# Gate banks handed over one at a time, two down products ahead of the turned norm, and beta behind the third rate, in a two-layer gated transformer block

### What is the reference?

```python
# layer 0: softmax attention with 8 heads, then a ternary ("bitlinear") feed-forward
x = x + tanh(g_xattn[0]) * L0_xattn(layernorm(x), ctx, ctx, gamma)
x = x + tanh(g_ffn[0]) * L0_ffn(layernorm(x), w1, w2)      # 256 -> 1024 (gelu) -> 256, both inputs rounded
# layer 1: a decayed state summary per sequence, added, normed, scaled by gamma, shifted by beta
x = x + tanh(g_xattn[1]) * (layernorm(layernorm(x) + summary) * gamma + beta)
h = layernorm(x)
logits = h @ Wg.T; the best 2 of 8 experts; rw = their weights
for k in range(2):
    x1 = h @ W1.T + lora(A1, B1, expert k)                  # 256 -> 896
    x3 = h @ W3.T + lora(A3, B3, expert k)
    x2 = silu(x1) * x3
    out += (x2 @ W2.T + lora(A2, B2, expert k)) * rw[k]     # 896 -> 256
x = x + tanh(g_ffn[1]) * out
```

### What was edited?

The first of the two products of `first` and `second` waits for silu, and only the second product for the gate. `turn_z` comes behind `down(0)` and `down(1)`, `route` right behind it, `down(2)` and `down(3)` behind the route. On GpSimd the addition of beta goes behind the third `rstd`. Ahead of the steps, the next to last `add` goes behind the rounding of the hidden rows of chunk 0, the last one into the first step, and the low half of B3 behind the routing.

```diff
--- before.py
+++ after.py
@@ -800,6 +800,8 @@
             def step(c, e, g):
                 if c is not None:
                     need(pool, "spread", c, 6)
+                    if c == 0:
+                        add(TILES // 2 - 1)
                     weigh(c, 0)
                 for s in range(1, FT):
                     if e is not None and s <= 4:
@@ -821,10 +823,10 @@
                 if c is not None:
                     weigh(c, 2 * FT - 1)
                 if e is not None:
+                    rstd(e, "mv3", "rstd3", 4)
                     need(pool, "xm", e, 1)
                     nc.gpsimd.tensor_tensor(xchunk4(e), xchunk4(e), t["beta"][:, :].unsqueeze(1).to_broadcast([P, CT, D]),
                                             ALU.add).then_inc(sem("xb"), 1)
-                    rstd(e, "mv3", "rstd3", 4)
                     rstd(e, "mv4", "rstd4", 5, shift=True)
 
                     need(pool, "gap", e, 1)
@@ -839,21 +841,20 @@
             begin_rate(1)
             gain(LAST - 1)
             begin_rounded(1)
-            add(LAST - 1)
             for j in range(CT):
                 hidden_rounded(0, j)
             need(pool, "ssq", 0, 4)
             nc.gpsimd.tensor_tensor(sm[:, 9, :], sm[:, 8, :], powers[:, 1, :], ALU.pow).then_inc(sem("norm2"), 1)
+            add(LAST - 1)
             rstd(0, "mv2", "rstd2", 1, shift=True)
             gain(LAST)
+            rstd(0, "mv3", "rstd3", 4)
             need(pool, "xm", 0, 1)
             nc.gpsimd.tensor_tensor(xchunk4(0), xchunk4(0), t["beta"][:, :].unsqueeze(1).to_broadcast([P, CT, D]),
                                     ALU.add).then_inc(sem("xb"), 1)
-            rstd(0, "mv3", "rstd3", 4)
             rstd(0, "mv4", "rstd4", 5, shift=True)
             need(pool, "gap", 0, 1)
             nc.gpsimd.tensor_tensor(sm[:, 12, :], powers[:, 2, :], sm[:, 11, :], ALU.pow).then_inc(sem("exp_gap"), 1)
-            add(LAST)
             run(step)
 
         @block.scalar
@@ -1315,9 +1316,9 @@
             summary_out(1)
             low_half("B1")
             x_low(0)
-            low_half("B3")
             top_two(0)
             routing_turned(0)
+            low_half("B3")
             low_half("B2")
 
             def step(c, e, g):
@@ -1405,9 +1406,9 @@
                 if f < 2:
                     need(pe, "a_lo", c, 2 * f + 2)
                     need(pe, "p_read", c, 0)
-                else:
-                    need(pe, "gated", c, AT[f - 2, 1] + 1)
                 for w, wt in enumerate(("W1", "W3")):
+                    if f >= 2:
+                        need(pe, ("silu", "gated")[w], c, AT[f - 2, 1] + 1)
                     out = X[:, 2 * (f % 2) + w, :]
                     fs = slice(f * P, (f + 1) * P)
                     products(out, [((t[wt + "_hi"][:, k, fs], t[wt + "_lo"][:, k, fs]),
@@ -1424,8 +1425,8 @@
 
                 if f == 0:
                     need(pe, "a_masked", c, 8)
-                need(pe, "gated", c, AT[f, 0] + 1)
                 for w in range(2):
+                    need(pe, ("silu", "gated")[w], c, AT[f, 0] + 1)
                     for k in range(2):
                         last = lora(w, k, f, 1, X[:, 2 * (f % 2) + w, :], k == 1)
                 last.then_inc(sem("fd"), 1)
@@ -1571,19 +1572,18 @@
                         for q in range(3):
                             back(c, q, fs)
                     back(c, 3, range(FT))
+                if c is not None:
+                    down(c, 0)
+                    down(c, 1)
                 if e is not None:
                     turn_z(e)
-                if c is not None:
-                    down(c, 0)
                 if e is not None:
                     route(e)
                 if c is not None:
-                    down(c, 1)
                     down(c, 2)
+                    down(c, 3)
                 if e is not None:
                     turn_routing(e)
-                if c is not None:
-                    down(c, 3)
                 for k in range(3):
                     if e is not None:
                         spread(e, (2 * k, 2 * k + 1))
```

### Where does the old version spend its time?

The page is one execution under the profiler, slowest core; times in us unless marked ns, Lnnn a source line. Parts: engine busy times, 40 slices in busy tenths (PEclk is TensorE's granted clock), DMA queues, the critical chain, the costliest instruction groups (busy, mean ns, idle before and its releaser), DMA issues.

```text
span 1358.6 us, 24311 instructions
## 1 busy us (share of the span) xinstructions
PE 1195.9 (88%) x8873; PEld 579.7 (43%) x8948; DVE 985.8 (73%) x1808; ACT 735.3 (54%) x1254; POOL 631.6 (46%) x880
## 2 busy tenths in 40 slices
PE   1787988888887699999999989989989998999988
PEld 0232333333333445464454454445546445445435
DVE  6896889988887786865865775785685686567434
ACT  1386888888886466247336526534623733642220
POOL 6454676766444336605614632642550561453241
PEclk9998999999998789999999999999999999999999
DMA  6668776777644200000000000000000000000000
GB/s 174 165 177 211 204 215 201 204 199 182 183 114 172 89 13 17 1 16 5 12 17 1 17 0 17 16 1 16 17 1 17 1 16 16 1 17 1 16 0 16
DMA packets 73789, 93.73 MB, mean 69 GB/s; under 512 B 12103, under 2 KB 50504, under 8 KB 73416
## 3 DMA queue, kind: packets, MB, share of 16 engines
q1 hardware_dynamic: 72662, 89.55, 23.2%
q10 hardware_dynamic: 1010, 2.63, 0.7%
HBM read 60.70 MB, written 30.41 MB: 67 GB/s over the span
## 4 chain that ended last, share of the span: by engine, by line
PE 51%; DVE 15%; DMA 12%; POOL 8%; issue 5%; SPq 4%; ACT 4%; DVEq 0%; POOLq 0%; ACTq 0%
PE bank L1392 40%; DMA parts_scratch<-second 10%; DVE neg_max L426 5%; DMA area<-parts_scratch 2%; DVE main L1033 2%; SPq L165 2%; DVE st L1022 2%; POOL sm L757 2%; PE bank L463 2%; POOL main L773 2%; POOL main L779 1%; ACT main L869 1%; PE bank L1483 1%; POOL x L825 1%; PE bank L1500 1%
## 5 line engine op out<-in xcount | busy, mean ns | idle before, releaser
L1392 PE MATMUL bank<-main,area 128*128 128x512 bf16 x1985 | 448.0, 379 | 8.3 <-DVE main L1040 6.7
L426 DVE TENSOR_REDUCE neg_max<-bank 128x4 f32<-128x1024 f32 x256 | 299.0, 1212 | 42.3 <-PE bank L468 41.8
L377 ACT ACTIVATE main<-bank 128x512 f32<-128x512 f32 x512 | 280.4, 603 | 62.3 <-PE bank L463 58.7
L1392 PEld LDWEIGHTS bank<-main,area 128*128 128x128 bf16 x2016 | 195.7, 98 | 239.5 <-issue 10.0
L463 PE MATMUL bank<-area 50*128 50x256 bf16 x1024 | 176.0, 279 | 50.5 <-DVE neg_max L426 20.7
L1392 PE MATMUL bank<-second,area 128*128 128x512 bf16 x823 | 190.6, 382 | 23.9 <-DVE main L1033 22.5
L468 PE MATMUL bank<-area 48*128 48x256 bf16 x1024 | 175.7, 291 | 37.8 <-DMA area<-parts_scratch 21.9
L768 POOL TENSOR_TENSOR main<-main,second 128x512 f32<-128x512 f32 x56 | 72.6, 1297 | 250.7 <-issue 150.7
L869 ACT ACTIVATE main<-bank 128x512 f32<-128x512 f32 x112 | 66.7, 596 | 225.3 <-PE bank L1392 225.3
L1033 DVE TENSOR_TENSOR main<-main,bank 128x512 f32<-128x512 f32 x112 | 77.0, 687 | 132.9 <-ACT main L869 131.5
L497 PE MATMUL bank<-main,area 128*32 128x256 f32 x2048 | 167.7, 401 | 0.3 <-ACT main L377 0.3
(11 more groups left out here) (175 smaller groups left out, 1591.0 us busy)
## 6 DMA issues: line engine op xcount, KB each, us to landing
area<-parts_scratch SPq DMA_DIRECT2D x128, 192.0 KB
parts_scratch<-second SPq DMA_DIRECT2D x32, 384.0 KB, 5.2
pv_scratch<-second SPq DMA_DIRECT2D x32, 256.0 KB
parts_scratch<-second SPq DMA_DIRECT2D x32, 128.0 KB, 7.3
area<-in_values_dram SPq DMA_DIRECT2D x16, 256.0 KB, 5.8
area<-pv_scratch SPq DMA_DIRECT2D x16, 256.0 KB
area<-inverse_scratch SPq DMA_DIRECT2D x16, 256.0 KB
h<-summaries SPq DMA_DIRECT2D x32, 128.0 KB
```

The source lines that it names most:

```text
L377: nc.scalar.activation(probs[:, i % PROBS, :, :].rearrange("p a q -> p (a q)"), s2[:, place_of_head[i] % 3, :], ACT.Exp, scale=SCALE).then ...
L426: nc.vector.tensor_reduce(neg_max[:, T % 2, :, h, :], s1[:, 2 * (n % 2):2 * (n % 2) + 2, :].rearrange("p b (m l) -> p b m l", m=2), AX.X, ...
L1392: last = mm(out, lhs[a], rhs[b], start=start and i == k == 0, stop=stop and 3 * i + k == n - 1, skip_group_check=True)
```

### How fast was the old version?

| | |
|---|---|
| median of three runs | 1359.91 us |
| profiled execution: own time, span | 1360.38 us, 1358.6 us |
| TensorE matmul busy | 1195.9 us (88%) |
| VectorE busy | 985.8 us (73%) |
| ScalarE busy | 735.3 us (54%) |
| GpSimd busy | 631.6 us (46%) |
| chain that ended last, by engine | TensorE 51%, VectorE 15%, DMA 12%, GpSimd 8%, issue 5% |

### What happened to the run time?

Change in run time: -1.5%.

The changed kernel takes 1339.42 us, the median of four runs (1334.02 to 1343.67 us), beside 1359.59 us of the kernel before. The ratio is 0.985 (95% interval 0.9814 to 0.9887): 1.5% faster, some 20 us.

A forecast was written before the change was run, and what follows sets the result against it. The prediction took TensorE to set the token stage's end. Gates 10.5 and 3.7 us, order 5.6, beta 2, prologue 4.5 less 2.5 came to about 24 us, less 2 for new waits: 1338 us, range 1328 to 1349.

The forecast's parts named there:

- The gates: Token stage, TensorE: about 0.75 us saved per gate wait, two a chunk for seven chunks (10.5 us), 3.7 us in the last.
- the third wait: The gate wait behind 761 us in a chunk: not counted, as VectorE's chain sets the pace and the saving turns up later.
- The new order: Two down products cover the turned norm's 2.6 us wait; new waits 1.2 and 0.6 us; gain 0.8 us a chunk, 5.6 us.
- the moved beta: Beta's GpSimd addition behind the third rate frees a VectorE subtraction but may hit the block's products: 0.3 us a chunk, 2 us.
- The prediction's own way to a loss: VectorE's chain sets the period, moved beta stalls it 1 us a chunk, prologue loses 2.5 us: about 1367 us; slower 0.04.
- the 2 us taken off for new waits: A deduction of 2 us for new waits from the summed gain of about 24 us.
- the prologue: Ahead of the steps: hidden rows stop waiting behind a DMA-bound addition, 4.5 us; last addition and B3's low half give back 2.5 us.
- The predicted 22 us: Whole kernel: the gain left from about 24 us of summed terms after 2 us off for new waits; forecast 1338 us.

### Why was the prediction right in its time, and wrong in some of its steps?

**The main cause.** The change saves time because TensorE waits less at two handovers of a step: between 600 and 1340 us its wait for the gate fell from 20.9 to 4.9 us and its wait for the turned norm from 15.8 us to nothing. The first is the gate: the two products that refill a pair of banks were held until silu (0.61 us) and the gate product (0.70 us) had both ended, and now only silu stands ahead of the first. Made alone in the kernel before, this took a step at full clock from 109.86 to 108.40 us and gave a ratio of 0.9904 (0.9866 to 0.9942), 10 us by the medians and 13 us by the ratio; taken out of the changed kernel it left a ratio of 0.9938 in place of 0.985. The second is the turned norm, the transposes of the normed rows: two products of the way down, down(0) and down(1), ahead of them cover a wait of 2.6 us and leave waits of 1.1 and 0.5 us for two later results. That takes the step from 108.40 to 107.36 us (an estimate: 109.03 us, measured with the new order and beta where it was, less 1.67 us of lower clock). With the old order put back the changed kernel took 1355.63 us, a ratio of 0.9959.

Taking out the gates costs 12 us and taking out the order 15 us, each with some 6 us of uncertainty, where the whole is 20 us. The 15 us hold more than the order: with beta's addition moved, the old order makes TensorE wait 4.6 us for the norm and leave the wait at the lower clock, where it waits 2.6 us with beta unmoved. The gates themselves do not lengthen that wait.

**The gates: right, in size too.** The prediction counted two waits of 0.75 us in each of seven steps, 10.5 us, and 3.7 us in the last chunk, and left the third wait out because VectorE's chain sets the pace behind it. The gates alone made the step 1.46 us shorter at the same clock (109.86 to 108.40 us), 10.2 us for seven; in the last chunk the gate waits fell from 7.1 to 3.4 us; and the third wait reappeared in part ahead of the last blocks of the way back (5.7 to 7.3 us in six steps).

**The order and beta: right in the sum, not in the parts.** The new order was put at 0.8 us a chunk (2.6 us of wait covered, 1.2 and 0.6 us of new waits) and the moved beta at 0.3 us. At full clock a step of the change takes 107.26 us (measured once, with the old prologue), 1.14 us under the gates alone. The order has 1.0 us of it, as its waits say: 2.6 us gone, 1.1 and 0.5 us new. Beta has 0.12 us: with beta where it was the step took 109.03 us, with beta moved 108.91 us. The prediction said that the freed subtraction would gain 0.3 us; it did get shorter by 1.5 us, but the moved addition then held up the products of the block by 2.1 us, and VectorE reached the masks of down(0) 0.56 us later. A wait of 1.25 us ahead of the last blocks of the way back went, and one of 1.14 us ahead of down(0) came.

**What failed: the parts were priced one by one.** The prediction added the order and beta as if neither changed the other. Within the new order beta is worth almost nothing; with the old order the moved beta lengthens the turned norm's wait from 2.6 to 4.6 us, and the kernel takes 1355.63 us, by the medians more than the 1351.62 us of the gates alone. The prediction's own way to a loss, that the moved beta stalls VectorE's chain, came true there, and the new order is what hid it.

**What failed: the clock was left out.** The granted clock falls to about half, the level of 1.2 GHz, right behind the route (the products that make the experts' logits), which follows waits of 1.14 and 1.10 us, and 42 matmuls take 6.4 us in place of 4.8. It costs 1.67 us in six of seven steps, where the kernel before paid it in two: 6.7 us lost. At the head of the first step the clock stayed low for longer, another 1.6 us. No term of the sum held these 8.3 us; the 2 us taken off for new waits covered part of them by luck. That the waits bring the clock down is argued from where it falls: the seventh step has waits of 0.92 and 1.10 us and no fall, and with the old prologue put back the changed kernel had the same waits without a fall in its first and fourth step.

The Trainium skill, page "TensorE: Matmul & The Clock Gate", section "A second HAM failure mode: psum-queue depth-cycling", tells of a kernel in which TensorE pauses briefly between groups of matmuls so often that its clock swings between the two levels. The trace agrees in six of the seven steps: no wait in this stretch is over 1.14 us, and the windows behind it read 0.55 and 0.60.

**What failed: the prologue was sized too small.** The prediction gave the moves in the work ahead of the steps 4.5 us of gain and 2.5 us given back by the last addition and the low half of B3. The rounding of the hidden rows did stop waiting behind an addition for its DMA, and the chain from the end of the attention to the first step went from 71.35 to 64.75 us, 6.6 us. Nothing of it is seen to be given back in this profile: the first step took 0.7 us more than before, but 2.6 us less for gates, order and beta, and 1.67 and 1.6 us more for the lower clock, make up that figure by themselves. With twelve matmuls put between the turned norm and the route, TensorE waited 0.36 us for VectorE's masks at the head of the first step; the other runs of this prologue show no such wait.

**The ledger.** Gates 13.9 us, order and beta 8.0 us (seven steps of 1.14), prologue 6.6 us, clock minus 6.7 and minus 1.6 us: 20.2 us, against 20.0 us between the two profiles from the end of the attention on. The predicted 22 us were near by luck: a prologue 4.6 us better than foreseen and the 2 us of margin made up for most of the 8.3 us of clock. What the prologue is worth in time was not resolved by the timed runs (with the old prologue put back the ratio was 0.9852, with the new one 0.985); it rests on the traces, in which three profiles with the old one took 71.35 to 72.14 us over this stretch and five with the new one 63.02 to 65.83 us.

### What carries over to other kernels?

When an engine waits for a result that consists of two buffers, wait for each where it is first used; the work that fits in between is free. Price each edit with the others in place: the moved addition was worth 0.12 us a step in one order of TensorE's work and made a wait 2 us longer in the other. Look at the granted clock behind clusters of short waits, as their cost can be the wait and then the slower matmuls behind it, and compare profiles only after counting where the clock fell in each. An addition moved on GpSimd to free one VectorE instruction held up another one here, so ask which of the two is waited for.

### What did the runs show of the hardware that was not expected?

The granted clock fell behind waits of no more than 1 to 1.5 us, one behind the other: in the changed kernel behind the route, and with twelve matmuls put ahead of the route behind the turned routing. Where it fell changed with the order of the work, it did not fall every time that the same waits came, and where steps with and without it can be compared one fall cost 1.5 to 1.7 us. The same kernel also differs from run to run with it: of 13 runs of the kernel before, the fastest, 1357.50 us, had a mean granted clock of 0.981, and the slowest, 1366.71 us, one of 0.969. It is not all of the difference, as one of 1364.11 us had 0.976.

A VectorE instruction with two inputs from SBUF was held up while an addition ran on GpSimd: the subtraction took 2.22 us beside beta's addition and 0.69 us without, the four products of the block 3.77 us beside it and 1.66 us without. The Trainium skill, page "SBUF — State Buffer", section "Who interferes with whom", says that a VectorE instruction with two SBUF inputs contends with a GpSimd instruction that reads SBUF; the trace agrees, with these four numbers.
